# A new time table for a 32-clip audio tower: score and shifted-score heads in runs of two and two, four residual buffers, another load order

### What is the reference?

```python
h = tok(x)                       # conv of 5 taps as one einsum, relu, batch norm: 252 rows x 256
h = h + token_attn(layernorm(h)) # scores on 1024 key tokens, l2 norm, gelu, value tokens
h = h + lora_ffn(layernorm(h))   # top 2 of 8 routed low-rank blocks per row
h = h + attn(layernorm(h))       # set 0: 16 heads of 16, softmax
xm = layernorm(h)
xm += sum_m mix[m] * mha_m(ln(xm))           # sets 1 and 2: 16 heads each, softmax
h = h + xm + top2_experts(ln(xm))            # 2 of 8 experts chosen per clip, gelu
```

### What was edited?

Four things. (1) The table is another one, with PERIOD 1037 for 1204: two score heads and two shifted-score heads stand at the same place of the period, 24 such places in it, for example `attend.1.0`, `attend.1.1`, `score.2.6` and `score.2.7`; from the conv's columns to the last expert sum a clip now takes about 4.0 periods instead of 3.0. (2) There are four buffers for the residual rows in place of three; `product` and `diagonal` now share one buffer to make room. (3) SyncE loads the variance with a semaphore of its own, then the conv's weights, then everything else; ScalarE issues no loads any more. (4) GpSimd clears the q tables ahead of the batch norm's root instead of behind it. The FRONT set of PSUM fills is another one too.

```diff
+STREAMS = 4
-PERIOD = 1204
+PERIOD = 1037
 PLAN = """
...
-    score_out.2.12@3749 score.2.5@3776 attend.1.0@3777 attend.1.1@3782 score.2.6@3783 attend_out.1.2@3793
...
+    score_out.2.4@4026 score_out.2.5@4026 v_out.2@4031 mix_weights@4034 attend_out.1.0@4041 attend.1.0@4045
+    attend.1.1@4045 score.2.6@4045 score.2.7@4045 score_out.2.6@4078 score_out.2.7@4088 score_out.2.8@4089
+    score_out.2.9@4096 attend.1.2@4136 attend.1.3@4136 score.2.8@4136 score.2.9@4136 score_out.2.10@4167
...
+    attend_out.2.6@4679 attend_out.2.7@4680
+    attend_out.2.8@4683 experts_load@4690 attend_out.2.9@4694 weigh_out.2.0@4697 attend_out.2.10@4699
...
-        hf = [sb(f"hf{i}", [TT, 2, D]) for i in range(3)]
+        hf = [sb(f"hf{i}", [TT, 2, D]) for i in range(STREAMS)]
...
-        product = sb("product", [TT, 2, D])
-        diagonal = sb("diagonal", [TT, 2, TT])
+        shared = sb("shared", [TT, D])
+        product = shared
+        diagonal = shared[:, 0:2 * TT].rearrange("p (t q) -> p t q", t=2)
...
-                load(bn_root, "bn_var", conv_in)
+                load(bn_root, "bn_var", bn_var_in)
                 load(conv_w, "conv_w", conv_in)
...
                 def weights():
+                    sp.dma_start(key_rows, inp["key_rows"][:, :, :]).then_inc(key_rows_in, 16)
+                    load(keys, "keys", keys_in)
                     load(values, "values", token_in)
                     load(route, "route", token_in)
                     load(routed, "routed", token_in)
+                    for st in range(SETS):
+                        sp.dma_start(heads_w[st], inp["qkv_w"][:, st, :, 0:2 * D]).then_inc(heads_in, 16)
...
-                act.dma_start(key_rows, inp["key_rows"][:, :, :]).then_inc(key_rows_in, 16)
-                act.dma_start(keys[:, :, :], inp["keys"][:, :, :]).then_inc(keys_in, 16)
-                for st in range(SETS):
-                    act.dma_start(heads_w[st], inp["qkv_w"][:, st, :, 0:2 * D]).then_inc(heads_in, 16)
...
-                    if c >= 3:
-                        dve.wait_ge(y_stored[c % 3], 16 * (c // 3))
+                    if c >= STREAMS:
+                        dve.wait_ge(y_stored[c % STREAMS], 16 * (c // STREAMS))
...
-                pool.wait_ge(const_ready, 4)
-                pool.wait_ge(conv_in, 16 * 6)
-                link(pool.tensor_scalar(bn_root[:, :], bn_root[:, :], EPS, None, ALU.add))
-                pool.tensor_tensor(bn_root[:, :], bn_root[:, :], neg_half[:, :], ALU.pow).then_inc(bn_root_ready, 1)
                 for i in range(TABLES):
                     last = pool.memset(qT[i][:, :, :].bitcast(F32), 0.0)
                 last.then_inc(tables_zero, 1)
+                pool.wait_ge(const_ready, 4)
+                pool.wait_ge(bn_var_in, 16)
+                link(pool.tensor_scalar(bn_root[:, :], bn_root[:, :], EPS, None, ALU.add))
+                pool.tensor_tensor(bn_root[:, :], bn_root[:, :], neg_half[:, :], ALU.pow).then_inc(bn_root_ready, 1)
```

More of the change, by code:

```diff
@@ new lines @@
+    x_load@0 x_columns@1057 conv.0@1098 conv.1@1099 batch_norm@1107 norm_token.1@1108 n1@1154 rows_token.1@1163
+    x_columns_out@1169 gram@1181 gram_out@1216 n1_out@1233 diagonals@1264 spread@1293 spread_out@1328 keys.0@1341
+    keys.1@1348 keys.2@1362 keys.3@1363 keys_out.0@1386 keys_out.1@1386 token_values.0.0@1388 keys_out.2@1411
+    keys_out.3@1411 token_values.0.1@1446 token_values.1.0@1449 token_values.1.1@1471 token_values_out@1472
+    norm_token.2@1485 rows_token.2@1530 n2@1628 n2_out@1649 route@1670 route_out@1685 gates@1689 gap_exp@1700
@@ new lines @@
+    ceg_columns_out@1770 ceg_columns@1772 ffn@1887 ffn_out@1921 norm_token.3@1923 rows_token.3@1946 n3_out@1961
+    n3@1963 lok.0@1987 hik.0@1997 k.0@2004 place_k.0@2010 q.0@2093 loq.0@2105 v.0.0@2168 v.0.1@2169 score.0.0@2196
+    score.0.1@2196 place_q.0@2212 hiq.0@2224 score.0.2@2227 score.0.3@2227 score_out.0.0@2227 score_out.0.1@2229
+    score_out.0.2@2279 score_out.0.3@2280 score.0.4@2285 score.0.5@2285 score_out.0.4@2328 score.0.6@2338
+    score.0.7@2338 score_out.0.5@2345 v_out.0@2369 score_out.0.6@2381 score_out.0.7@2382 score_out.0.8@2461
@@ new lines @@
+    score.0.8@2482 score.0.9@2482 score.0.10@2486 score.0.11@2486 score_out.0.9@2499 score_out.0.10@2500
+    score_out.0.11@2505 score.0.12@2525 score.0.13@2525 score.0.14@2549 score.0.15@2549 score_out.0.12@2553
+    score_out.0.13@2560 score_out.0.14@2567 place_max.0@2568 score_out.0.15@2583 max_split.0@2584 max_columns.0@2670
+    max_columns_out.0@2712 attend.0.0@2780 attend.0.1@2780 attend.0.2@2782 attend.0.3@2782 attend_out.0.0@2782
+    attend_out.0.1@2782 attend_out.0.2@2782 attend_out.0.3@2784 attend.0.4@2792 attend.0.5@2792 attend_out.0.4@2792
@@ new lines @@
+    attend_out.0.5@2798 attend_out.0.6@2809 attend_out.0.7@2815 attend_out.0.8@2836 attend.0.6@2839 attend.0.7@2839
+    weigh.0.0@2844 attend_out.0.9@2845 attend_out.0.10@2850 weigh_out.0.0@2868 attend_out.0.11@2869
+    weigh_out.0.1@2876 attend_out.0.12@2880 attend.0.8@2881 attend.0.9@2881 attend_out.0.13@2881
+    attend_out.0.14@2908 attend_out.0.15@2909 attend.0.10@2933 attend.0.11@2933 weigh.0.1@2938 attend.0.12@2955
+    attend.0.13@2955 weigh_out.0.2@2972 weigh_out.0.3@2976 context.0.0@2977 attend.0.14@2986 attend.0.15@2986
@@ new lines @@
+    weigh.0.2@2986 context_out.0.0@2990 weigh.0.3@2992 context.0.1@3004 context_out.0.1@3019 norm_mix.4@3020
+    rows_mix.4@3030 norm_mix.5@3032 rows_mix.5@3058 n4@3372 place_k.1@3390 n4_out@3402 k.1@3421 lok.1@3434 q.1@3447
+    hik.1@3470 loq.1@3482 hiq.1@3535 place_q.1@3557 k.2@3583 place_k.2@3607 score.1.0@3624 score.1.1@3624
+    score_out.1.0@3626 score_out.1.1@3628 place_q.2@3630 lok.2@3661 score_out.1.2@3662 q.2@3668 hik.2@3675
+    place_max.1@3675 score_out.1.3@3676 hiq.2@3679 score.1.2@3682 score.1.3@3682 score.1.4@3698 score.1.5@3698
@@ new lines @@
+    loq.2@3708 score_out.1.4@3712 score_out.1.5@3719 score_out.1.6@3777 score_out.1.7@3790 v.1.0@3802
+    score_out.1.8@3804 score_out.1.9@3805 v.1.1@3813 v_out.1@3814 score.1.6@3817 score.1.7@3817 score.1.8@3819
+    score.1.9@3819 score.1.10@3829 score.1.11@3829 score_out.1.10@3853 score_out.1.11@3858 score.1.12@3876
+    score.1.13@3876 score_out.1.12@3886 score.1.14@3918 score.1.15@3918 max_columns_out.1@3919 score_out.1.13@3919
+    mean0@3925 score_out.1.14@3934 score_out.1.15@3938 score_out.2.0@3941 score.2.0@3970 score.2.1@3970 v.2.0@3978
@@ new lines @@
+    score_out.2.1@3980 v.2.1@3991 score.2.2@3992 score.2.3@3992 logits.0@4005 max_split.1@4008 score_out.2.2@4009
+    max_columns.1@4015 logits_exp.0@4018 logits_out0@4019 score_out.2.3@4019 score.2.4@4023 score.2.5@4023
+    score_out.2.4@4026 score_out.2.5@4026 v_out.2@4031 mix_weights@4034 attend_out.1.0@4041 attend.1.0@4045
+    attend.1.1@4045 score.2.6@4045 score.2.7@4045 score_out.2.6@4078 score_out.2.7@4088 score_out.2.8@4089
+    score_out.2.9@4096 attend.1.2@4136 attend.1.3@4136 score.2.8@4136 score.2.9@4136 score_out.2.10@4167
@@ new lines @@
+    attend_out.1.1@4179 score_out.2.11@4181 bias_rows@4199 attend.1.4@4201 attend.1.5@4201 score.2.10@4201
+    score.2.11@4201 attend.1.6@4216 attend.1.7@4216 score.2.12@4216 score.2.13@4216 weigh.1.0@4217
+    score_out.2.12@4220 attend.1.8@4246 attend.1.9@4246 score.2.14@4246 score.2.15@4246 weigh.1.1@4247
+    score_out.2.13@4259 attend_out.1.2@4262 attend_out.1.3@4266 attend.1.10@4270 attend.1.11@4270
+    score_out.2.14@4274 score_out.2.15@4275 max_columns.2@4283 attend_out.1.4@4293 max_split.2@4293
@@ new lines @@
+    attend_out.1.5@4300 attend.1.12@4301 attend.1.13@4301 attend_out.1.6@4302 weigh.1.2@4316 attend_out.1.7@4319
+    attend_out.1.8@4325 context.1.0@4327 attend_out.1.9@4329 weigh_out.1.0@4334 weigh_out.1.1@4338
+    attend_out.1.10@4352 place_max.2@4352 attend.1.14@4359 attend.1.15@4359 attend_out.1.11@4365
+    max_columns_out.2@4366 attend_out.1.12@4369 weigh_out.1.2@4392 attend_out.1.13@4394 attend_out.1.14@4408
+    attend_out.1.15@4409 attend.2.0@4412 attend.2.1@4412 weigh.1.3@4433 weigh_out.1.3@4446 context_out.1.0@4467
@@ new lines @@
+    context.1.1@4499 context_out.1.1@4514 attend_out.2.0@4530 attend.2.2@4556 attend.2.3@4556 attend.2.4@4560
+    attend.2.5@4560 attend_out.2.1@4577 cT.0@4586 attend.2.6@4599 attend.2.7@4599 attend_out.2.2@4607 weigh.2.0@4608
+    attend.2.8@4623 attend.2.9@4623 wo.0@4630 attend_out.2.3@4637 attend_out.2.4@4651 attend_out.2.5@4657
+    wo_out.0@4658 attend.2.10@4661 attend.2.11@4661 cT_out.0@4675 attend_out.2.6@4679 attend_out.2.7@4680
+    attend_out.2.8@4683 experts_load@4690 attend_out.2.9@4694 weigh_out.2.0@4697 attend_out.2.10@4699
@@ new lines @@
+    attend_out.2.11@4712 attend.2.12@4719 attend.2.13@4719 weigh.2.1@4719 attend_out.2.12@4724 attend_out.2.13@4728
+    weigh_out.2.1@4729 weigh.2.2@4732 attend.2.14@4735 attend.2.15@4735 weigh_out.2.2@4735 context.2.0@4737
+    weigh.2.3@4743 context.2.1@4744 context_out.2.0@4747 attend_out.2.14@4755 attend_out.2.15@4757
```

(42 more changed lines are left out.)

8 lines of the change are left out of this document (4 added, 4 removed).

### What did one profiled run look like?

How to read it: one execution, slowest core, us unless ns; L and a number is a source line. 1 busy time by engine, 2 the same in 40 slices (tenths; PEclk the granted TensorE clock), 3 DMA queues, 4 the chain that set the end, 5 groups by cost and what they waited for, 6 DMA issues and landing times. The chain is left out here.

```text
span 3498.1 us, 62237 instructions
## 1 busy us (share of the span) xinstructions
PE 3310.9 (95%) x22896; PEld 2453.5 (70%) x22896; DVE 2177.3 (62%) x5470; ACT 1567.8 (45%) x3268; POOL 246.8 (7%) x462
## 2 busy tenths in 40 slices
PE   5699999999999999999999999999999999999987
PEld 4566777777777776777776677777677777677754
DVE  4366665667666567676566676666666656766552
ACT  1245444555444454444454444454544455544443
POOL 1000000000000000000000000000000000000000
PEclk9799999999999999999999999999999999999996
DMA  2222443332343333334333334333234333234330
GB/s 98 41 63 51 84 83 66 70 72 55 74 84 76 66 69 66 60 84 83 66 67 63 58 84 84 66 70 66 51 84 83 70 66 75 56 70 82 74 72 28
DMA packets 209859, 243.09 MB, mean 69 GB/s; under 512 B 23234, under 2 KB 191766, under 8 KB 209176
## 3 DMA queue, kind: packets, MB, share of 16 engines
q1 hardware_dynamic: 208456, 235.45, 33.2%
q10 hardware_dynamic: 1104, 3.67, 0.3%
HBM read 78.94 MB, written 8.26 MB: 25 GB/s over the span
## 5 line engine op out<-in xcount | busy, mean ns | idle before, releaser
L1156 DVE TENSOR_REDUCE row_max<-score 126x2 f32<-126x504 f32 x1536 | 985.9, 678 | 191.7 <-PE score L674 180.1
L896 ACT ACTIVATE room<-prob 126x504 f32<-126x504 f32 x1536 | 830.6, 593 | 379.4 <-PE prob L700 366.4
L674 PE MATMUL score<-kT,qT 62*126 62x252 f32 x3072 | 519.2, 322 | 67.0 <-DMA qT<-q_lo 34.2
L700 PE MATMUL prob<-qT,kT 64*126 64x252 f32 x3072 | 516.7, 322 | 24.3 <-ACT room L896 17.3
L674 PEld LDWEIGHTS score<-kT,qT 62*126 62x126 f32 x3072 | 332.4, 187 | 248.9 <-issue 104.5
L700 PEld LDWEIGHTS prob<-qT,kT 64*126 64x126 f32 x3072 | 338.3, 186 | 214.8 <-ACT room L896 145.8
L774 PE MATMUL front<-experts,hidT 128*126 128x256 f32 x1024 | 247.4, 390 | 0.0
L715 PE MATMUL back<-room,vaug 126*32 126x252 f32 x3584 | 239.9, 386 | 0.9 <-ACT room L896 0.9
L597 PE MATMUL front<-values,gelT 128*126 128x256 f32 x1024 | 236.4, 379 | 0.0
L1294 POOL TENSOR_SCALAR var<-mv 126x2 f32<-126x2 f32 x192 | 41.9, 218 | 2604.9 <-DVE mv L988 2604.9
L774 PEld LDWEIGHTS front<-experts,hidT 128*126 128x126 f32 x1024 | 186.0, 189 | 35.9 <-issue 0.2
(11 more groups left out here) (175 smaller groups left out, 4985.2 us busy)
## 6 DMA issues: line engine op xcount, KB each, us to landing
experts<-in_fw SPq DMA_DIRECT2D x128, 512.0 KB, 5.0
kT<-k_hi SPq DMA_DIRECT2D x384, 126.0 KB, 3.7
qT<-q_hi SPq DMA_DIRECT2D x384, 126.0 KB, 4.0
kT<-k_lo SPq DMA_DIRECT2D x192, 126.0 KB, 3.6
qT<-q_lo SPq DMA_DIRECT2D x192, 126.0 KB, 4.2
out<-hf SPq DMA_DIRECT2D x32, 252.0 KB
xs<-in_x SPq DMA_DIRECT2D x32, 128.0 KB, 2.2
qT<-maxT SPq DMA_DIRECT2D x192, 15.8 KB
```

The source lines that it names most:

```text
L674: last = pe.matmul(score_bank[n % 2][0:TT, tt * TP:(tt + 1) * TP], qT[i][r:r + MAX_ROW, p, tt * TT:(tt + 1) * TT], kT[i][r:r + MAX_ROW, p, ...
L700: last = pe.matmul(prob_bank[n % 2][0:TT, tt * TP:(tt + 1) * TP], kT[i][r:r + HW, p, tt * TT:(tt + 1) * TT], qT[i][r:r + HW, p, :], start= ...
L896: act.activation(probs[:, n % RING, :, :], prob_bank[n % 2][0:TT, 0:2 * TP].rearrange("p (k t) -> p k t", k=2), ACT.Exp, scale=SCALE[st]). ...
L1156: dve.tensor_reduce(row_max[SET_N[c, st] % 2][:, :, h], score_bank[n % 2][0:TT, 0:2 * TP] .rearrange("p (t k) -> p t k", t=2), AX.X, ALU.m ...
```

### What were the times without the change?

| what | value |
|---|---|
| measured time, median of 3 | 3501.55 us (3495.04 to 3507.02) |
| profiled execution, its time | 3499.91 us |
| its span | 3498.1 us |
| TensorE matmul busy | 3310.9 us, 95% |
| VectorE busy | 2177.3 us, 62% |
| ScalarE busy | 1567.8 us, 45% |
| mean granted TensorE clock | 0.978 |
| token-value matmuls of one clip to those of the next (timeline, 1499.73 and 1604.10 us) | 104.4 us |
| runs of score and shifted-score matmuls in that period (timeline, added up from each run's start to the next other matmul, waits inside included) | about 36 runs, 24.5 us |

### Faster or slower?

The edit saved 0.5% of the run time.

The changed kernel took 3485.6 us (median) against 3502.5 us for the kernel before: a ratio of 0.995, 95% interval 0.9938 to 0.9961. It is half a per cent faster; 3225 us had been forecast.

The account below looks back on a forecast made before the run. TensorE was taken to bound the kernel, so its work order counts: 3501 - 259 (table) - 12 (start) + 10 (fill) = 3240 us, set at 3225 because run lengths are a little shorter; range 3110 to 3340.

Parts of the forecast that it names:

- the start: First matmul, waiting 22.8 us for the batch norm's diagonal: with the variance waited for alone, 10 to 14 us less.
- The table's mechanism: TensorE's head runs: two shifted-score and two score heads together take 0.74 us against 1.00 us separately, with one switch fewer.
- The switch: TensorE between full-array and head matmuls: about 0.2 us each; twelve fewer a clip give 2.4 us.
- the sum for the head runs and their waits: TensorE's head runs per clip: 24 x 0.74 = 17.8 us against 24.5 us with waits inside, 6.7 us less.
- all waits of the new order: TensorE, each clip: about 1 us taken back for new runs standing close together and score banks needing to be read first.
- The fill: Pipeline growing from about three to four periods: takes back some 10 us in all.
- The way named for a slower outcome: SyncE's expert load ahead of the second set's maxima, and paired banks, stall TensorE 10 us a clip: about 3550 us; slower 0.08.

### Why the forecast missed

**What made the kernel half a per cent faster is the start; the new table by itself gained nothing that is clear of the noise.** With the old table put back and the new loads, buffers and start kept, the kernel took 3489.9 us, 0.9960 of the kernel before (0.9949 to 0.9971); the whole change gave 0.9950 (0.9938 to 0.9961), and the two intervals overlap. The first matmul moved from 22.80 to 8.86 us, 13.9 us, where 10 to 14 had been forecast.

**The table's mechanism was right, its size was not.** The forecast said that a head run (matmuls of one or more heads between two other stages) of two score and two shifted-score heads takes 0.74 us against 1.00 us in two runs, and that each run costs a switch of about 0.2 us beside full-array matmuls. In the trace a run of two and two that waits for nothing takes 0.66 us to the next matmul, and a lone run of two heads 0.43 (the 0.50 of the forecast is the length of its record, which overlaps the next one), so joining two saves 0.20 us. The runs fell from 33 to 24 a clip (36 had been counted by eye); ten of the 33 held two and two already. Nine fewer are worth 9 x 0.20 = 1.8 us.

The switch is there as well: eight full matmuls take 1.73 us with no head run beside them, 1.83 with one and 1.92 with two. The Trainium skill, "TensorEngine Tiling (Array Packing)", Key Properties, says that changing the tiling mode drains TensorE; these times agree. The head matmuls have another number type (F32R) as well, so the trace does not tell which of the two is paid for. But beside the sixteen weighing matmuls of 32 columns no price shows: they take 0.99 us with head runs on both sides and with none. The sides of head runs that meet other matmuls than these or the transposes of the maxima fell from 45 to 34 a clip, which is worth 11 x 0.1 = 1.1 us, where 2.4 had been forecast. Together the new order is worth 2.9 us a clip as long as it makes no new waits, an estimate from these numbers.

**The step that failed is the sum for the head runs and their waits.** It set 24 new runs of 0.74 us, which wait for nothing, against the old runs' 24.5 us with their waits inside, and gave back 1 us for all waits of the new order. Measured, the head runs fell from 24.3 to 22.3 us a clip where 17.8 had been forecast, and the rest of TensorE's time rose from 79.7 to 81.2 where the forecast comes to 78.5 (104.4 - 24.5 - 2.4 + 1): 4.5 and 2.7 us, the whole of the 7.2 between the forecast period of 96.3 and the measured 103.5. Without waits the 24 new runs would take about 15.8 us and the 33 old ones about 17.6 (0.43 us for a run's first two heads, 0.23 for each further two, counting scores and shifted scores as heads of their own); so both tables hold some 6.5 us of waiting and slow matmuls in their head runs. The period fell by 0.53 us of the possible 2.9.

**The largest new wait is at the layer norm ahead of the experts.** That norm is a chain over TensorE, VectorE, GpSimd and VectorE again: 4.62 us from VectorE's addition to the normalised rows. The old table let TensorE come to the transposes of these rows 6.44 us after the addition, when the rows had been done for 2.3 us. The new one has it there after two head runs; it waits 1.15 us for the rows in every clip, and around that pause the granted clock goes from 1.00 to 0.50, from 2.4 to 1.2 GHz, in every clip.

**That this pause, with the low clock that comes with it, costs at least 1.1 to 1.2 us a clip is shown by three runs.** Shortening the chain by 0.85 us (GpSimd's residual addition moved out of the way of the normalised rows) shortened the clip by 1.21 us, to 3450.4 us in all; shortening it by 0.67 us (the norm on 32 columns) by 1.11 us, to 3453.0 us; filling the pause with three extra matmuls and leaving the chain alone by 1.14 us, to 3452.8 us. Off the chain nothing was to be had: taking 2.9 us of VectorE's maxima out of the same stretch changed the clip by 0.00 us (3484.1 us), and 2.2 us of ScalarE's exponentials by 0.15 us (3480.6 us), within the noise. With the transposes placed one head run later the chain was as long as ever, and TensorE waited for maxima that VectorE takes behind it (3540 us).

**How much of that is the chain and how much the clock is an estimate only.** The three extra matmuls brought the time at the low clock from 8.3 to 2.3 us a clip, so 6.0 us of it cost about 1.1 us; it had looked like four for all, since some 8% of the time is at the lower level. The two runs with a shorter chain had 3.1 and 2.4 us less of the low clock, too. At that price about half of their gain came by the clock and about 0.6 us of each by the chain itself.

**A part of the shortfall stays as read, not tried.** The wait of 1.15 us and the low clock's 1.1 us are together about as large as the 2.4 us that are missing from the possible 2.9; no run removed both. Of the waits inside the head runs, the two runs under the chain take 2.88 us even when nothing behind them waits for the rows (with the three extra matmuls in the pause), where two without waits would take 1.3: the second waits for its PSUM banks (0.56 us of it is recorded as a wait for ScalarE's exponentials), as the forecast had foreseen for a few runs and priced at 1 us in all. Three runs elsewhere are 1.3 us longer than 0.66 us each, and four behind the transposes 2.1 us, partly at the low clock. Which of these waits would go first was not separated; an attempt to move eight runs apart made new waits and took 3669 us.

**The fill was mis-sized.** The deeper pipeline was forecast to cost 10 us. After the last clip's samples the new table needs 353 us to the end, the old one 298. With the clips' faster entry set against it, the depth costs some 22 us, and that eats the 22 us by which the new table's shorter period beats the old table's, in the run with the old table, over 31 clips.

**The way named for a slower outcome did not come.** The expert load ahead of the second set's maxima in SyncE's queue stopped nothing: in the middle of the run no wait of TensorE ends on a transfer, and the longest is the one for the normalised rows.

### What carries over to other kernels?

When a table of stages is rearranged so that the busiest engine's own work gets cheaper, price old and new order alike, both with their waits or both without: here 24.5 us with waits against 17.8 without promised 6.7 us, of which 1.8 were the new order's. Then look up each serial chain that leaves this engine and returns to it, and see what work the new order leaves under it: a chain of 4.6 us, with two head runs under it, held TensorE for 1.15 us in every period, whatever the busy shares say. Test an engine that seems to pace a stretch by taking work from it on the chain and off the chain; here one gained 1.1 us and the other nothing. And price a deeper pipeline at its end, from the last clip's entry to the last store, not only by its period.
